# Experts' steps: a first layer split in two halves around the second layer and the next turn

## The diff under test

TensorE's step was: turn slots of unit `at-1`, the whole first layer of `at-2`, turn back `at-4`, second layer of `at-3`. It becomes: two chunks of the first layer of `at-2`, second layer of `at-3`, turn slots of `at-1`, the other two chunks of `at-2`, turn back `at-3`. ScalarE's step is put in the order in which TensorE's results now come. VectorE's step keeps its order, with the last lag 3 in place of 4, so there is one step less.

```diff
+HALF = FC // 2
-LAG_IN, LAG_MID, LAG_Y, LAG_OUT = 1, 2, 3, 4
+LAG_IN, LAG_MID, LAG_Y, LAG_OUT = 1, 2, 3, 3
...
-            def take_mid(n):
+            def take_mid(n, chunks=range(FC)):
...
-                for f in range(FC):
+                for f in chunks:
...
 # ScalarE
             def step(at):
                 if at < UNITS and RANK[at] >= 2 and at == RANK_AT[RANK[at]]:
                     split_w1(RANK[at])
-                if has(at, LAG_IN, 5):
-                    slots_high(at - LAG_IN)
                 if has(at, 0, 6):
                     normalize_slots(at)
                 if has(at, LAG_MID, 4):
-                    take_mid(at - LAG_MID)
+                    take_mid(at - LAG_MID, range(0, HALF))
                 if has(at, LAG_Y, 3):
                     take_y(at - LAG_Y)
+                if has(at, LAG_IN, 5):
+                    slots_high(at - LAG_IN)
+                if has(at, LAG_MID, 4):
+                    take_mid(at - LAG_MID, range(HALF, FC))
...
 # TensorE
             def step(at):
+                if has(at, LAG_MID, 4):
+                    mid(at - LAG_MID, range(0, HALF))
+                if has(at, LAG_Y, 4):
+                    second(at - LAG_Y)
                 if has(at, LAG_IN, 5):
                     turn_slots(at - LAG_IN)
                 if has(at, LAG_MID, 4):
-                    mid(at - LAG_MID)
+                    mid(at - LAG_MID, range(HALF, FC))
                 if has(at, LAG_OUT, 3):
                     turn_y(at - LAG_OUT)
-                if has(at, LAG_Y, 4):
-                    second(at - LAG_Y)
```

## The computation

```python
h = item_feat @ W_item.T + b_item                       # 10000 x 128
x = x + relu(adj @ h + layernorm(x) @ W_user.T + b_user)    # adj is 10000 x 10000
t = layernorm(x)                                        # 10000 tokens of 128
p = softmax(t @ gate_w + gate_b); e = argmax(p); g = p[e]
# each token goes to its expert e (8 experts, capacity 1563, later ones dropped)
y = relu(t @ w1[e] + b1[e]) @ w2[e] + b2[e]             # 128 -> 512 -> 128
x = x + nan_to_num(g * y)                               # dropped tokens get 0
```

## Where the time went without the edit

| what | value |
|---|---|
| median of 3 runs | 1337.58 us (1336.89 to 1338.09) |
| the profiled execution's own time | 1335.84 us |
| its span | 1334.0 us |
| granted TensorE clock, mean over the span | 0.993 |
| TensorE, VectorE, ScalarE, GpSimd busy over the span | 1302.6, 1190.5, 917.7, 606.0 us |
| the same from 1220 to 1240 us, in the experts' steps | 20.00, 15.43, 16.39, 15.89 us of 20 |

### Its profile

One profiled execution on the slowest core, in us unless ns is written; L12 is line 12 of the kernel. 1 busy time (PEld: TensorE's weight loads), 2 busy tenths in 40 slices (PEclk: granted clock), 3 DMA queues, 4 the chain that ended last, 5 costly groups with the idle time before them and its releaser, 6 DMA issues. The chain is left out here.

```text
span 1334.0 us, 19239 instructions
## 1 busy us (share of the span) xinstructions
PE 1302.6 (98%) x5962; PEld 1070.9 (80%) x5962; DVE 1190.5 (89%) x1808; ACT 917.7 (69%) x840; POOL 606.0 (45%) x353
## 2 busy tenths in 40 slices
PE   8999999999999999999999999999999999899994
PEld 7788888888888888888888888888888888577772
DVE  6898999899999999999999999999999999677775
ACT  5666767667677677676676766776677665588772
POOL 5630072450633605326154161441624536867877
PEclk9999999999999999999999999999999999999998
DMA  9989999999999999999999999999999997343310
GB/s 361 355 340 383 405 382 386 400 369 370 394 386 400 369 377 400 379 401 371 383 404 379 400 375 395 404 394 398 386 389 384 383 375 275 92 117 99 83 45 5
DMA packets 101862, 446.67 MB, mean 335 GB/s; under 512 B 29029, under 2 KB 39539, under 8 KB 101815
## 3 DMA queue, kind: packets, MB, share of 16 engines
q1 hardware_dynamic: 74447, 423.00, 82.6%
q0 software_dynamic: 21408, 12.84, 3.8%
q10 hardware_dynamic: 5960, 10.24, 2.4%
HBM read 432.90 MB, written 23.88 MB: 342 GB/s over the span
## 5 line engine op out<-in xcount | busy, mean ns | idle before, releaser
L756 DVE TENSOR_TENSOR a_lo<-raw,a_hi 128x2000 fp32r<-128x2000 f32 (+1 forms) x400 | 868.4, 2197 | 48.4 <-ACT a_hi L573 45.5
L573 ACT CAST a_hi<-raw 128x2000 fp32r<-128x2000 f32 (+1 forms) x400 | 725.1, 1826 | 252.7 <-DMA raw<-adj_m 134.8
L1267 PE MATMUL bank<-a_hi,h_hi 128*128 128x500 f32 x1560 | 610.9, 392 | 4.9 <-POOL h_lo L1133 3.1
L1269 PE MATMUL bank<-a_hi,h_lo 128*128 128x500 f32 x1560 | 606.2, 389 | 0.0
L1278 PE MATMUL bank<-a_lo,h_hi 128*128 128x500 f32 x1560 | 419.7, 390 | 0.3 <-DVE a_lo L756 0.3
L1267 PEld LDWEIGHTS bank<-a_hi,h_hi 128*128 128x128 f32 x1560 | 293.5, 188 | 66.2 <-issue 7.2
L1269 PEld LDWEIGHTS bank<-a_hi,h_lo 128*128 128x128 f32 x1560 | 294.0, 188 | 57.9
L1278 PEld LDWEIGHTS bank<-a_lo,h_hi 128*128 128x128 f32 x1560 | 291.7, 188 | 58.6 <-DVE a_lo L756 0.9
L1148 POOL TENSOR_TENSOR late<-ve,neghalf 125x4 f32<-125x4 f32 x20 | 53.3, 2667 | 577.9 <-DVE ve L773 577.9
L1157 POOL DMA_INDIRECT records<-late,slot x80 | 179.1, 2239 | 22.6 <-issue 22.6
L1230 POOL DMA_INDIRECT out<-raw x101 | 135.5, 1342 | 39.3 <-issue 31.9
(11 more groups left out here) (149 smaller groups left out, 801.8 us busy)
## 6 DMA issues: line engine op xcount, KB each, us to landing
raw<-adj_m SPq DMA_DIRECT2D x379, 1000.0 KB, 11.0
raw<-adj_m SPq DMA_DIRECT2D x22, 500.0 KB, 5.9
xT<-x_t ACTq DMA_DIRECT2D x20, 250.0 KB, 9.8
spread<-user_rstd SPq DMA_DIRECT2D x20, 250.0 KB, 5.2
late<-items_t SPq DMA_DIRECT2D x19, 256.0 KB, 4.3
xb<-x ACTq DMA_DIRECT2D x20, 224.0 KB
raw<-records SPq DMA_DIRECT2D x14, 191.8 KB
raw<-records SPq DMA_DIRECT2D x9, 255.8 KB
```

The costliest lines, as they stand in the source:

```text
L573: last = nc.scalar.copy(a_hi[:, g % HI_RING, half:m], raw[:, g % RAW, half:m])
L756: last = v.tensor_tensor(a_lo[:, g % RAW, 0:m], raw[:, g % RAW, 0:m], a_hi[:, g % HI_RING, 0:m].bitcast(F32), ALU.subtract)
L1267: nc.tensor.matmul(acc[q][:, 0:BLOCK], h_hi[:, k * HID:(k + 1) * HID], a, start=(k == 0), stop=False)
L1269: last = nc.tensor.matmul(acc[q][:, 0:BLOCK], h_lo[:, k * HID:(k + 1) * HID], a, start=False, stop=False)
```

## A guess before measuring

The prediction took TensorE to bound the experts' steps. Wait and operand change, together 0.2 us in each of 26 steps, made 5.2 us; less 1.8 this left 3 us or so, hence 1340.3 us, range 1335.5 to 1344.5.

## On the chip

New time over old: 1.0057, so slower.

The changed kernel takes 1344.08 us (median of 7 runs, 1343.34 to 1349.81) against 1337.58 us (1336.29 to 1338.19, 7 runs): ratio 1.0057, 95% interval 1.0045 to 1.0068. It is slower by 6.5 us. The two profiled executions lie 8.65 us apart: the one before is 1.7 us faster than its median, the one after 0.4 us slower.

What follows compares the result with a forecast made beforehand.

Steps and rivals of the forecast that it cites:

- TensorE sets the pace and has no slack: In the experts' steps, TensorE runs without a gap and bounds them; the end moves with the third-from-last unit's turn back.
- The wait: Before the next unit's first layer, TensorE waits for operands: 0.1 us in most steps, 0.35 in one of four.
- The extra change between f32 and split operands: In each step TensorE changes once more between f32 and split operands, estimated at 0.05 to 0.1 us.
- The gain of 1.8 us from an earlier turn back: At the kernel's end, one first layer less ahead of each turn back brings the end about 1.8 us earlier.
- the case in which TensorE never waits: In the steps, hand-overs are fast enough and the operand change free; only the earlier turn back remains, giving 1335.5 us.

## Looking back

### Why the prediction was right in its direction and too small

**The main cause.** The change closes a short loop: the slots of a unit are turned in the middle of a step, and the unit's first layer opens the next step. Between the two TensorE has half a first layer and a turn back. In the same time ScalarE must take out a second layer and make the high part of the turned slots, and VectorE their low part, as the first layer needs both. In three of four steps TensorE waits for that low part, 0.21, 0.40 and 0.41 us, and its cycle of four units goes from 22.10 to 23.11 us. With the turn put back in front of the step and VectorE making that low part before a new expert's weights, all else left as changed, the cycle was 22.10 us again and the kernel took 1338.31 us, ratio 1.0002 to the kernel before. With 0.5 us more of first layer in the loop (one chunk to three) and the same VectorE order, the time fell from 1342.48 to 1339.7 us and the cycle from 22.90 to 22.43.

**TensorE sets the pace and has no slack.** Right. The time follows its cycle in every run with the turn back in its new place and lag: 23.11 us gave 1344.08, 22.90 gave 1342.48, 22.66 gave 1340.49, 22.43 gave 1339.7, 22.10 gave 1338.31. Set against the kernel before that was timed beside each, these are 6.5, 5.0, 3.0, 1.6 and 0.3 us more. From the first to the last that is 1.01 us times six cycles, 6.1 us, against 6.2 measured.

**The wait, forecast at 0.1 us in most steps and 0.35 in one of four, 0.14 or so on average.** This is the first of two terms that failed. The mechanism was right, the size too small: 1.02 us in four steps, 0.25 on average, 6.1 us in 24 steps, where some 3.6 had been set for 26. (The forecast's own two figures average 0.16.) The step that turns a unit of 496 columns was near (0.41). What was left out is VectorE's queue. Its order puts the new expert's weights ahead of the slots, and once for each expert both came behind the gating of a four-tile unit that the new lag placed there. After the change the low part was begun at 1253.08 though its input was ready by 1252.82. With that order turned round alone the cycle was 22.90 us and the kernel took 1342.48 us, so this part is 0.21 us of the cycle and 1.6 us of the time. The rest includes 0.19 us in the same step and 0.21 in a step behind the take-out of a 496-column second layer, both put at 0.1; the fourth step, put at 0.1 too, does not wait.

**The extra change between f32 and split operands, forecast at 0.05 to 0.1 us for each step.** The first layer takes split operands, the turns and the second layer plain f32. Wrong, and it hid part of the miss of the wait. The kernel before with only its first layers halved around the second layer, which has as many of these changes as the changed kernel, kept a cycle of 22.10 us and took 1336.6 us, ratio 0.9997. In the changed kernel each unit's first layer does take 0.08 us longer in two halves; but it is made up elsewhere, since a turn back that nothing holds is followed by the first layer in 0.25 us (0.36 for four tiles), and before by the second layer in 0.33 (0.43).

**The gain of 1.8 us from an earlier turn back, with nothing set for the start of the stage.** This is the second term that failed: 1.8 us were taken off the sum, and a wait at the start that was put at nothing took as much. One first layer is out of the way of each turn back, but at the start of the stage TensorE stood 2.26 us at the first turn back in its new place. It waited for ScalarE, which had waited 2.43 us for the records of a later unit ahead of that take-out. In the kernel before, TensorE had a whole first layer to run at that point, and the take-out was done by its end. The wait is not owed to the early turn back alone: with the last lag back at four and all else as changed, TensorE waited 3.17 us at the next first layer instead, behind the same late records.

With the slots turned in front of the step and their low part made first, the cycle was 22.10 us again and this wait was down to 0.4 us or less. The time was then 1338.31 against 1338.06 us, and the trace shows 1.0 us of the gain at the third unit from last and half of it lost behind that. So a gain of 1.8 us shows nowhere at the end of the kernel; the case in which TensorE never waits had been put at 1335.5 us. Where the rest of it goes stays open.

The two failed terms explain the size. Waits of 0.25 us in 24 steps (6.1 us), less 1.8, plus 2.3, give 6.6 us, against 6.5 measured. That it meets so closely is in part luck: between the two profiled executions it is 7.55 us at the third unit from last, once the 0.85 us ahead of the changed steps are taken off. The forecast's terms were 5.2 and 1.8, which make 3.4 and not the 2.7 us that it gave; and 1.8 us off 1337.6 is 1335.8, not 1335.5.

**The shorter last lag by itself**, which the forecast did not treat. With the lag alone put back, and all else as changed, the kernel took 1348.73 us, 4.7 us more, since the last units are turned back one step later; but its cycle was 22.89 us in place of 23.11. So the shorter lag is no loss as a whole, and yet it has the same part in the wait as VectorE's order: with lag four a three-tile unit is gated ahead of the new expert's weights. The split of the 4.7 us is not shown, as the wait at the start grew as well.

On order, the Trainium skill says in "PSUM — Partial Sum Buffer", section "Engine vs sequencer instructions", that the queues of ScalarE, VectorE and GpSimd are strictly first in, first out. The trace agrees: the take-out of unit 3, whose second layer had ended by 1161.43, began at 1169.89, behind a normalization that waited 2.43 us.

### What to carry to other kernels

When a stage is moved in a software pipeline on an engine without slack, write down for each value how much work lies on that engine between the operation that makes it and the one that needs it, and set against it the whole chain of the other engines, their queues included; in the three steps that waited, counted from the start of the take-out, half a first layer and a turn back left TensorE free after 1.4 to 1.5 us and did not cover a chain of 1.6 to 1.74 us, while a whole step did. Do it for the first steps of the stage as well, where the loads are still late. Where the lags shift, look which rare operations now meet on one engine: here a four-tile gating and the new expert's weights.

### What was not expected of the hardware

A change between f32 and split operands on TensorE costs nothing that the pace shows: 22.10 us for a cycle with one and with two such returns from f32 to split operands in each step. And a busy column of TensorE is no measure of waits below half a microsecond: over 90 us (1205 to 1295) it stands at 90.00 before and at 88.67 after, 1.33 us of idle time, while by the pace cycles that are 4.6% longer lose about 3.9 us in such a stretch. And a wait can cost more than its length: in the changed kernel, where TensorE waited 2.26 us at the start of the stage, its granted clock was 0.50 (1.2 GHz) from 1171 to 1174; with the last lag put back it waited 3.17 us there, and the clock was 0.50 from 1169 to 1175. What sets the difference stays open.
